# Subtracting the softmax maximum on TensorE through a negated identity, in a graph attention layer

### Which function is being tuned?

```python
scores = jnp.einsum('ehd,ehd->eh', q[dst], k[src] + ep[:, None, :]) * scale
scores = scores * ew[:, None]
m = jax.ops.segment_max(scores, dst, num_segments=n)
ex = jnp.exp(scores - m[dst])
s = jax.ops.segment_sum(ex, dst, num_segments=n)
attn = ex / s[dst]
out = jax.ops.segment_sum(attn[:, :, None] * v[src], dst, num_segments=n)
```

### What does the change do?

The vector subtraction and the transpose of its result go. In their place one accumulation in PSUM: the line times the identity, and the maximum (`reach`) times a negated identity, made once. Waits that named the subtraction now name the completed maximum or the turned exponents.

```diff
@@ transpose_exponents (TensorE)
                 need(pe, s_carry, step_of(it, c) + 1)
-                need(pe, s_below, step_of(it, c) + 1)
-                tr(bank(5, P), below, ident[:, :]).then_inc(s_ex_ps, 1)
+                mm(bank(5, P), line, ident[:, :], start=True, stop=False)
+                need(pe, s_max, step_of(it, c) + 1)
+                mm(bank(5, P), reach, negative, start=False, stop=True).then_inc(s_ex_ps, 1)
@@ subtract_maximum, now complete_maximum (VectorE)
                 v.scalar_tensor_tensor(reach, flag_line(c, 3), carry[:, 1:2], reach, ALU.add, ALU.max)\
                     .then_inc(s_max, 1)
-                need(dve, s_max, step_of(it, c) + 1)
-                need(dve, s_ex_ps, step_of(it, c))
-                v.tensor_tensor(below, line, reach, ALU.subtract).then_inc(s_below, 1)
@@ scan_lines (VectorE)
-                need(dve, s_max1, step_of(it, c))
+                need(dve, s_ex_ps, step_of(it, c))
                 scan(reach[:, ::-1], flag_line(c, 1)[:, ::-1], ahead[:, ::-1], -BIG).then_inc(s_reach, 1)
@@ place_line (ScalarE)
-                hold(act, (s_line_ps, step_of(it, c) + 1), (s_below, step_of(it, c)))
+                hold(act, (s_line_ps, step_of(it, c) + 1), (s_ex_ps, step_of(it, c)))
@@ load_flags (SyncE)
-                hold(sp, (s_below, step_of(it, c) - ROUND + 1))
+                hold(sp, (s_max, step_of(it, c) - ROUND + 1))
@@ ahead of the edge stage (TensorE, VectorE)
             gather_queries(0, 0)
+            pe.wait_ge(s_negative, 1)
...
             dve.wait_ge(s_tables_out, 16 * (CCH + 2))
+            v.tensor_scalar(negative, ident[:, :], -1.0, None, ALU.mult).then_inc(s_negative, 1)
```

More of the change, by code:

```diff
@@ L140, in graph_layer @@
         reach, at = carve(r_tmp, at, (P,), fp32)
-        below, at = carve(r_tmp, at, (P,), fp32)
+        negative, at = carve(r_tmp, at, (P,), fp32)
         ex, at = carve(r_tmp, at, (ROUND, SLOTS, H), fp32)
@@ L299, in graph_layer @@
         s_max = sem("maximum_complete")
-        s_below = sem("maximum_subtracted")
+        s_negative = sem("negative_identity_made")
         s_ex_ps = sem("exponents_transposed")
@@ L1394, in scan_links, with complete_maximum @@
                     .then_inc(s_drop, 1)
-            def subtract_maximum(it, c):
+            def complete_maximum(it, c):
                 need(dve, s_carry, step_of(it, c) + 1)
@@ L1464, in group @@
                 if g == 0 and chain:
-                    subtract_maximum(it, first)
+                    complete_maximum(it, first)
                 if g == 3:
```

### What does the profiler show before the change?

The page is one execution under the profiler, slowest core; times in us unless marked ns, Lnnn a source line. Parts: engine busy times, 40 slices in busy tenths (PEclk is TensorE's granted clock), DMA queues, the critical chain, the costliest instruction groups (busy, mean ns, idle before and its releaser), DMA issues. The chain is left out here.

```text
span 1980.4 us, 38735 instructions
## 1 busy us (share of the span) xinstructions
PE 1693.2 (85%) x9470; PEld 1262.4 (64%) x9470; DVE 1694.7 (86%) x3224; ACT 1192.1 (60%) x4658; POOL 1061.7 (54%) x1137
## 2 busy tenths in 40 slices
PE   6996888888888888888888888888886899999998
PEld 4553566666565666656566565555664688888886
DVE  6794999999999999999999999999995566666664
ACT  4662577777777777777777777777776122222222
POOL 4765766666666666666666666666650222222121
PEclk9997799999999999999999999999997899999999
DMA  6325887788887777887877788877871011001110
GB/s 206 111 95 191 243 237 226 230 227 230 231 233 225 224 229 225 235 233 227 240 225 231 226 233 229 228 223 222 229 218 59 22 33 33 29 25 33 33 33 27
DMA packets 208827, 341.16 MB, mean 172 GB/s; under 512 B 31239, under 2 KB 145173, under 8 KB 208613
## 3 DMA queue, kind: packets, MB, share of 16 engines
q0 software_dynamic: 70960, 235.73, 40.6%
q1 hardware_dynamic: 136117, 101.76, 17.7%
q10 hardware_dynamic: 1536, 1.21, 0.2%
HBM read 317.56 MB, written 21.02 MB: 171 GB/s over the span
## 5 line engine op out<-in xcount | busy, mean ns | idle before, releaser
L657 POOL DMA_INDIRECT sb_r_ring<-kv_table,sb_index x880 | 857.6, 975 | 447.0 <-issue 419.4
L703 ACT ACTIVATE sb_r_ring<-sb_r_ring,sb_r_tmp 128x33 f32<-128x33 f32 x3520 | 782.7, 310 | 5.9
L996 PE MATMUL ps<-sb_r_ring,sb_r_tmp 128*128 128x264 f32 x1760 | 512.3, 416 | 6.9 <-DVE sb_r_q L1436 3.1
L960 PE MATMUL ps<-sb_r_q,sb_r_tmp 128*128 x2640 | 356.4, 286 | 47.9 <-DVE sb_r_tmp L1331 24.3
L960 PEld LDWEIGHTS ps<-sb_r_q,sb_r_tmp 128*128 128x128 bf16 x2640 | 254.0, 102 | 153.5 <-issue 108.9
L996 PEld LDWEIGHTS ps<-sb_r_ring,sb_r_tmp 128*128 128x128 f32 x1760 | 313.1, 198 | 47.0 <-issue 13.7
L703 ACT ACTIVATE sb_r_tmp<-ps 1x256 f32<-1x256 f32 (+1 forms) x385 | 174.3, 453 | 267.0 <-PE ps L1004 121.2
L873 ACT ACTIVATE sb_r_ring<-ps,sb_cols 128x256 f32<-128x256 f32 x200 | 94.8, 474 | 344.0 <-PE ps L1106 344.0
L1339 DVE TENSOR_TENSOR sb_r_ring<-sb_r_ring,ps 128x1024 f32<-128x1024 f32 x220 | 267.7, 1217 | 15.9 <-DMA sb_r_ring<-kv_table,sb_index 15.8
L1349 DVE TENSOR_TENSOR sb_r_ring<-sb_r_ring,ps 128x1024 f32<-128x1024 f32 x220 | 267.2, 1214 | 0.0
L1357 DVE TENSOR_REDUCE sb_r_tmp<-sb_r_ring 128x32 f32<-128x1024 f32 x220 | 266.9, 1213 | 0.0
(11 more groups left out here) (144 smaller groups left out, 1791.4 us busy)
## 6 DMA issues: line engine op xcount, KB each, us to landing
sb_r_tmp<-rel_table SPq DMA_DIRECT2D x220, 128.0 KB
sb_r_tmp<-in_ef SPq DMA_DIRECT2D x440, 64.0 KB
sb_r_ring<-kv_table,sb_index POOLq DMA_INDIRECT x880
kv_table<-sb_r_ring SPq DMA_DIRECT2D x50, 260.0 KB, 2.1
sb_r_tmp<-flag_table SPq DMA_DIRECT2D x55, 128.0 KB, 5.1
sb_r_ring<-in_x SPq DMA_DIRECT2D x5, 1280.0 KB, 10.0
sb_r_ring<-in_x SPq DMA_DIRECT2D x25, 256.0 KB, 2.9
out<-sb_r_ring SPq DMA_DIRECT2D x25, 256.0 KB, 2.2
```

Of the source, the lines that this page charges most:

```text
L657: pool.indirect_dma_start(out=ring[:, c % RING, a, :], out_offset=None, in_=kv_table, in_offset=bass.IndirectOffsetOnAxis(ap=index[:, c // ...
L703: return nc.scalar.activation(out, in_, ACT.Copy, **kw)
L960: last = mm(queries_ps(c)[:, a, :], hotT[:, c % RING, a, :], part_of(blocks[c % 2 * GROUP_ITEMS + a // HALVES], part), start=(part == 0), ...
L996: last = mm(bank(6 + i, ROW), hot32[:, c % 2, a, :], ring[:, c % RING, a, D:KV], start=(half == 0), stop=(half == HALVES - 1))
```

### What were the times without the change?

| what | us |
|---|---|
| median of three runs | 1984.23 |
| the profiled execution's own time | 1982.23 |
| its span | 1980.4 |
| VectorE busy | 1694.7 (86%) |
| TensorE matmul busy | 1693.2 (85%) |
| ScalarE busy | 1192.1 (60%) |
| GpSimd busy | 1061.7 (54%) |

### What was expected?

VectorE was taken to bound the edge stage, busy 1250.67 of 1280 us. 1984.2 - 18.0 (subtractions) + 0.3 (negated identity) + 1 (low-clock allowance) = 1967.5 us, between 1962 and 1977.

### What happened to the run time?

Run time went down by 0.56%.

The changed kernel takes 1972.76 us (median of 4 runs, 1971.54 to 1975.36) against 1984.45 us for the kernel before (4 runs, 1983.28 to 1984.93): a ratio of 0.9944, with a 95% interval of 0.9926 to 0.9961. That is 11.7 us less, clear of noise. In a second session it took 1969.81 us (5 runs, 1966.38 to 1972.34) against 1982.46 us, a ratio of 0.9938 (0.9925 to 0.9952). The forecast was 1967.5 us, between 1962 and 1977, that is 16.7 us less.

A forecast was written before the change was run, and what follows sets the result against it.

The forecast's parts named there:

- What the subtraction costs a step: VectorE's queue, edge stage: 292 ns plus 35 ns of idle time, 327 ns in each of 55 steps.
- The price of the products: TensorE, turning the scores: about 0.4 us per 128-column product; first hides before the maximum, second begins about 0.3 us earlier.
- I expect no new wait in most steps ... I allow 1 us in all: VectorE's waits in the edge stage: none new in most steps; 1 us allowed in all for low clock.
- the 18 us: VectorE's queue, edge stage: 55 removed subtractions at 327 ns save 18.0 us.
- the slack at the exponential's first user on VectorE: Exponentials to VectorE: they end at 837.39, first needed at 839.86, a slack of 2.5 us hardly touched.
- the query products late: TensorE's queue: products delay the next group's query products, VectorE waits 0.4 us a step, 22 us back, 1988 us; slower: 0.05.

The follow-up runs named there:

- a reorder: The changed kernel with VectorE's fading of the sums moved behind the query product of the same group; 1977.72 us, ratio 0.9975.

### Why the prediction held, and where it was too high

**The main cause.** The change is faster because VectorE, which is busy 1249 of 1280 us in the middle of the edge stage, has one operation less in each of 55 steps. With that operation removed and TensorE left with its one transpose, the kernel ran at 1967.2 us against 1982.5 us. With the two products put in and the operation kept, it ran at 1982.6 us, a ratio of 0.9999 (0.9989 to 1.0008). The products have no part in the gain.

**What the subtraction costs a step: right.** The forecast put it at 292 ns and 35 ns of gap, 327 ns. A quiet step fell from 23.74 to 23.41 us. The copy behind it shows a longer record after (230 ns against 183), but the steps show no cost for it: records overlap. It is the distance between equal points of two steps that counts.

**The price of the products: about right, but neither hid as forecast.** A product of 128 columns was put at about 0.4 us and took 0.38, 0.64 where the clock was low. The first was to hide ahead of the wait for the maximum, and the second to begin 0.3 us earlier than the transpose had. Neither did: TensorE is still at earlier products (L996) when the maximum is ready, and goes on to these two without idle time. In a quiet step the first starts 0.28 us and the second 0.50 us behind the maximum's end; the transpose started 0.48 us behind it. The exponential still ended about when it did, 1.3 us behind the maximum in place of 1.2, as the two products start only 0.22 us apart. In low steps TensorE is 1.2 to 1.6 us behind the maximum, and both products lie behind it.

**"I expect no new wait in most steps ... I allow 1 us in all": the term that was mis-sized.** Of the 18 us, 5 to 6 did not come. The forecast measured the slack at the exponential's first user on VectorE, 2.5 us. The tighter one is further down. ScalarE makes the fade factors behind the exponential, 7.58 us behind it in a step with a low clock. Before, in such a step whose exponential ended 2.43 us behind the maximum (337.53 against 335.10), the factors lay ready 0.72 us ahead of VectorE (345.10 against 345.82):

```profile
334.75 0.35 DVE L1402 SCALAR_TENSOR_TENSOR sb_r_tmp<-sb_r_tmp 128x128 f32<-128x128 bf16 x1
...
337.25 0.28 ACT L823 ACTIVATE sb_r_tmp<-ps 128x128 f32<-128x128 f32 x1 [1.15 <-PE ps L1027]
...
344.83 0.27 ACT L829 ACTIVATE sb_r_tmp<-ps,sb_ones 128x8 f32<-128x8 f32 x1 [0.81 <-PE ps L1034]
...
345.82 0.43 DVE L1424 TENSOR_TENSOR sb_r_q<-sb_r_q,sb_r_tmp 128x264 f32 x1
```

VectorE starts 0.14 us behind the factors where it waits for them, so 0.58 us of this was free. The change drew on it from both sides: VectorE came 0.33 us earlier, and the products ended the exponential about 0.5 us later in a low step than one transpose did (2.94 against 2.43 us). That makes 0.84 us, 0.26 more than there was, and such steps lost up to 0.27 us. Neither half alone costs this where the clock is low for 3.4 us: with the subtraction left out and one transpose kept the factors lay ready in time, and with the products put in and the subtraction kept the fading started on time.

Together they cost 0.15 to 0.27 us in each of 16 steps of the first profile, and 1.1 us in each of three where the clock stayed low for 6.8 us. The last step, where the clock is low and VectorE waits in both kernels, lost 1.1 us more: the fading starts there 10.36 us behind the maximum, 9.29 before and 9.30 with the removal alone, and from there to the end the kernel is as long as it was. In the first profile VectorE waited 9.1 us at the fading, against 3.1 before; summed over the steps ahead of the last it started there 10.4 us later than in a quiet step, against about 0.5.

**A second loss in the same steps, which no forecast had.** When seven of eight heads were left unweighed in one of ScalarE's weighings, the factors of the short low steps lay ready 0.74 us ahead of VectorE, and the fading still came 0.14 us late. The operation ahead of it, which writes the one-hots, took 0.48 us in place of 0.35 there. In all traces it is long where the record of a GpSimd gather ends late inside it; with VectorE 0.33 us earlier and the gathers of a low step later, the two meet. Records over 0.40 us number 2 of 220 in the kernel before, 1 with the products alone, 13 with the removal alone and 29 in the changed kernel, where all 220 together are 3.4 us longer than before. In a step whose factors are late too, the later of the two sets the start, so the two losses don't add. That the gather is the cause is read from the traces; no run moved it alone, and spans on GpSimd are rough.

**What the products do not explain.** The kernel with the removal alone also fell 2.7 us short of 18. Its trace has two steps over 2 us longer, where TensorE waited for edge features. These waits are longer in every kernel with shorter steps: 22.1 and 21.3 us in all where VectorE's queue had its old length (23.74 us a quiet step), 25.4 where a reorder made the quiet step 23.59 us, and 29.0 to 33.0 in the five kernels and executions with 23.41 us. TensorE's own waits for them, before, after and with the removal alone (us in total, times, longest):

```profile
PE ps L982 <- DMA sb_r_tmp<-in_ef: 22.1, 30, 1.6
```

```profile
PE ps L982 <- DMA sb_r_tmp<-in_ef: 29.5, 29, 2.0
```

```profile
PE ps L982 <- DMA sb_r_tmp<-in_ef: 29.7, 33, 2.3
```

In one step of the changed kernel such a wait, of 2.0 us, was followed by a low clock and cost 1.8 us at the fading; in another, one of 1.1 us behind a low turn cost 0.9. That a faster step makes these loads later was not tested by itself, and how the shortfall of 5 to 6 us splits between the factors, the one-hot operation and the loads stays open: two sessions of the same changed kernel gave 1972.8 and 1969.8 us.

**A rival that was priced: the query products late.** The forecast's way to a slower kernel was that VectorE waits 0.4 us for the query products in every step. No profile shows such a wait step by step. TensorE is indeed behind at that place, but its delay reached VectorE by way of ScalarE and, as it seems, of GpSimd.

**The clock.** Both levels are in the changed kernel's trace: 1.00 (2.4 GHz) in a quiet step, from 1067.6 to 1070.0 us, and 0.50 (1.2 GHz) in the stretch from 1091.0 to 1093.4 us, where the products took 0.64 us in place of 0.38. The Trainium skill, in "TensorE: Matmul & The Clock Gate", section "What's actually happening", gives the same two levels, 2.4 GHz and half of it; by that the trace agrees, though the records lengthen by less than two. The same page of the Trainium skill, in "Part 4: PE-mode transpose", says that the full clock doesn't engage for transposes. The trace disagrees in part: among this kernel's matmuls the fp32 transpose took 0.30 us where the granted clock was full and 0.42 us at half. No run here shows transposes alone.

### What carries over to other kernels?

An operation taken from a full in-order engine returns its start-to-start time in each step, provided that every value which that engine takes from others is ready by more than the step gets shorter. So look for the slack not at the first user of what was changed but at each later handover to the full engine, and look at the worst steps (low clock, late loads) and not at a typical one. Work moved to an engine that isn't full is free only while its lateness stays inside that slack, and the shortening and the lateness draw on the same slack. A shorter queue also shifts each of its operations against the other engines, so compare the length of unchanged operations before and after, and judge a longer one by the start of the operation behind it.

### What did the runs show of the hardware?

- An fp32 transpose of 128x128 is one record of 0.30 us (0.27 where TensorE came to it without idle time); an fp32 product of the same size is two records, together 0.38 us, though its weights are loaded twice. At half clock they took 0.42 and 0.64 us.
- On VectorE an operation that needs the result of the one ahead of it starts later: 0.56 us behind the start of a 0.43 us operation, where an independent one starts 0.34 us behind. Putting a dependent pair side by side cost 0.18 us in each step.
- A bf16 operation of VectorE of 128x512 took 0.35 us, and 0.49 us where the record of a GpSimd gather ended 0.35 to 0.40 us into it; the operation behind it started as much as 0.16 us later.
- The number and length of low-clock stretches where the scores are turned differ between executions of one kernel. Two profiled executions of the changed kernel, with three and with no stretches of 6.8 us there ahead of the last step, had spans of 1971.7 and 1964.4 us. The changed kernel's spread of 6.0 us in five runs (1966.38 to 1972.34) was wider than the 3.0 us of the kernel before in fifteen (1981.36 to 1984.40).
